# Delta rule: bounds turned on TensorE, corner loads issued ahead of row stores, another order of TensorE's step

## The diff under test

- The bound of a head pair (`worst`, 64 rows) was stored to DRAM and loaded back as one row. It is now transposed by TensorE into PSUM, inside the step's state products, and VectorE reduces it from there.
- On SyncE's queue the corner and diagonal-block loads come straight after the load of `lower_b`, and the stores of `gate` and `q_cols` behind them. The load of the group's blocks (`blocks_l`) is split: three steps' rows ahead, the last step's rows at the end.
- The inverted blocks are no longer negated: the sign is put in when ScalarE transposes the loaded blocks, the diagonal is 1, one store goes out as soon as GpSimd is done, the other after ScalarE's transpose. ScalarE transposes the loaded blocks earlier in its step.
- TensorE's step ends with key-query products, output projection, w product, value transposes; the projection was between full products and key products, and the last two the other way round. VectorE adds the projection before it scales the values.
- In the drain all eight output blocks are loaded into the free `pmat` slots and the last projections read them there, with two PSUM halves in turn. The result is stored in eight pieces, one for each step.

The diff, cut to what these points name:

```diff
@@ -1076,17 +1076,14 @@
 
         def sync_step(z):
             sp, c, s, n, a, m, b1 = nc.sync, z.c, z.s, z.n, z.a, z.m, z.b1
-            if z.check_on:
-                sp.wait_ge(s_worst, c + 1)
-                waited(sp)
-                sp.dma_start(worst_d, worst[0:NI * GROUPS, 0:1]).then_inc(s_tw, 16)
-                sp.wait_ge(s_tw, 32 * c + 16)
-                waited(sp)
-                sp.dma_start(worst_row[:], worst_d.rearrange("p o -> o p")).then_inc(s_tw, 16)
             if z.kq_on:
                 sp.wait_ge(s_pm, nth(a - 1, 2))
                 waited(sp)
                 load_decay(sp, c + 1 + (s + 1) // NS, (s + 1) % NS)
+            if z.sub_on and s % 4 == 2:
+                sp.wait_ge(s_subx, z.group + 1)
+                waited(sp)
+                sp.dma_start(dinv_d[0, z.group], blocks_x[:]).then_inc(s_st_x, 16)
             if z.out_on:
                 sp.wait_ge(s_y, nth(n))
                 sp.wait_ge(s_st_y, nth(n - 1, 16))
@@ -1100,29 +1097,14 @@
                                  gamma_d.rearrange("(c h) (b s) t -> c s h b t", h=HP, b=B)[z.cm, z.sm, h][None]
                                  .to_broadcast([DH, B, P])).then_inc(s_ld_gam[z.sm % 2], 16)
             if z.sub_on and s % 4 == 2:
-                sp.wait_ge(s_neg, z.group + 1)
+                sp.wait_ge(s_turned, z.group + 1)
                 waited(sp)
-                for j, src in ((0, blocks_x), (1, blocks_l)):
-                    sp.dma_start(dinv_d[j, z.group], src[:]).then_inc(s_st_x, 16)
+                sp.dma_start(dinv_d[1, z.group], blocks_l[:]).then_inc(s_st_x, 16)
             if z.vg_on:
                 sp.wait_ge(s_inv[1], nth(b1))
                 sp.wait_ge(s_st_low, nth(m, 16))
                 waited(sp)
                 sp.dma_start(lower_b[:], lower_rows(z.cm, z.sm)).then_inc(s_ld_lower, 16)
-                sp.wait_ge(s_gate, nth(m))
-                sp.wait_ge(s_st_gate, nth(m - 1, 16))
-                waited(sp)
-                sp.dma_start(gate_d.rearrange("c p b (s t) -> c s p b t", t=P)[z.cm + 1, z.sm], gate[:, z.sm % 2])\
-                  .then_inc(s_st_gate, 16)
-            if z.kq_on:
-                sp.wait_ge(s_silq, nth(a))
-                sp.wait_ge(s_st_q, nth(a - 1, 16))
-                waited(sp)
-                sp.dma_start(q_cols_d.rearrange("c p b (s t) -> c s p b t", t=P)[c + 2, s], q_cols[:, s]).then_inc(s_st_q, 16)
-                if s == NS - 1:
-                    sp.wait_ge(s_tapk, nth(a))
-                    waited(sp)
-                    load_kq_weights(sp, c + 2)
             if z.sub_on and s % 4 == 2:
                 sp.wait_ge(s_st_x, 32 * (z.group + 2))
             if z.vg_on:
@@ -1135,8 +1117,28 @@
                     part = slice(k * BL, (k + 1) * BL)
                     sp.dma_start(inv_t[part, z.sm % 2, :, part], dinv_d[1, g][mine].rearrange("(i k) r x -> k r i x", k=QB)[k])\
                       .then_inc(s_ld_dinvt[z.sm % 2], 16)
+            if z.vg_on:
+                sp.wait_ge(s_gate, nth(m))
+                sp.wait_ge(s_st_gate, nth(m - 1, 16))
+                waited(sp)
+                sp.dma_start(gate_d.rearrange("c p b (s t) -> c s p b t", t=P)[z.cm + 1, z.sm], gate[:, z.sm % 2])\
+                  .then_inc(s_st_gate, 16)
+            if z.kq_on:
+                sp.wait_ge(s_silq, nth(a))
+                sp.wait_ge(s_st_q, nth(a - 1, 16))
+                waited(sp)
+                sp.dma_start(q_cols_d.rearrange("c p b (s t) -> c s p b t", t=P)[c + 2, s], q_cols[:, s]).then_inc(s_st_q, 16)
+                if s == NS - 1:
+                    sp.wait_ge(s_tapk, nth(a))
+                    waited(sp)
+                    load_kq_weights(sp, c + 2)
             if z.load_y_on:
                 load_y(sp, z)
+            if z.kq_on and s % 4 == 3:
+                sp.wait_ge(s_st_low, nth(a - 1, 16))
+                sp.wait_ge(s_st_x, 32 * (z.next_group + 1))
+                waited(sp)
+                load_blocks(sp, lower_d[c + 1, s - 3:s], 0)
             if z.vg_on:
                 sp.wait_ge(s_silv, nth(m))
                 sp.wait_ge(s_st_v, nth(m - 1, 16))
@@ -1169,22 +1171,31 @@
                 sp.dma_start(r_norm_d.rearrange("c (s t) n -> c s t n", t=P)[c + 2, s], r_norm[:, s]).then_inc(s_st_k, 16)
                 if s % 4 == 3:
                     sp.wait_ge(s_st_low, nth(a, 16))
-                    sp.wait_ge(s_st_x, 32 * (z.next_group + 1))
                     waited(sp)
-                    src = lower_d[c + 1, s - 3:s + 1]
-                    sp.dma_start(blocks_l[:], src.rearrange("q i e -> (q i) e")[:, 0:BL * P]
-                                 .rearrange("i (r y) -> i r y", y=P)[:, :, 0:BL]).then_inc(s_ld_blocks, 16)
+                    load_blocks(sp, lower_d[c + 1, s:s + 1], 3)
+
+        def load_blocks(sp, src, q):
+            n = src.shape[0]
+            sp.dma_start(blocks_l[q * QB * NI:(q + n) * QB * NI], src.rearrange("q i e -> (q i) e")[:, 0:BL * P]
+                         .rearrange("i (r y) -> i r y", y=P)[:, :, 0:BL]).then_inc(s_ld_blocks, 16)
 
         def load_y(sp, z):
-            sp.wait_ge(s_op, nth(z.n))
+            if z.drain:
+                if z.s == 0:
+                    sp.wait_ge(s_o, nth(z.n - 1))
+            else:
+                sp.wait_ge(s_op, nth(z.n))
             if not z.fill:
                 sp.wait_ge(s_st_y, nth(z.n - AHEAD, 16))
             if z.check_on:
                 sp.wait_ge(s_check, z.c + 1)
             waited(sp)
             if z.check_on or z.fill:
-                sp.dma_start(w_o[:], wo_d[0 if z.fill else z.c]).then_inc(s_wo, 16)
-            sp.dma_start(y_in[:], y_d.rearrange("c p b (s t) -> c s p b t", t=P)[0 if z.fill else z.c, z.s]).then_inc(s_ld_y, 16)
+                sp.dma_start(w_kq[:, 0, :] if z.drain else w_o[:], wo_d[0 if z.fill else z.c])\
+                  .then_inc(s_ld_last if z.drain else s_wo, 16)
+            sp.dma_start(pmat[:, z.s, 0:B, :] if z.drain else y_in[:],
+                         y_d.rearrange("c p b (s t) -> c s p b t", t=P)[0 if z.fill else z.c, z.s])\
+              .then_inc(s_ld_last if z.drain else s_ld_y, 16)
 
         def gpsimd_masks(pool):
             g = nc.gpsimd
...
@@ -1226,7 +1237,7 @@
             if piece == 0:
                 pool.wait_ge(s_turn, z.group + 1)
                 waited(pool)
-                then(g.memset(diagonal(blocks_x), -1.0))
+                then(g.memset(diagonal(blocks_x), 1.0))
             for j in SUB_SPLIT[piece]:
                 m = BL - 1 - j
                 prod = block_prod[:, 0:m * j].rearrange("p (i x) -> p i x", x=j)
...
@@ -1417,9 +1428,7 @@
                 x.activation(k_cols[:], k_cols[:], ACT.Silu).then_inc(s_silk, 1)
             if z.sub_on and s % 4 == 2:
                 act.wait_ge(s_subx, z.group + 1)
-                x.activation(blocks_l[:], blocks_x[:].rearrange("p i x -> p x i"), ACT.Copy, scale=-1.0).then_inc(s_turned, 1)
-                act.wait_ge(s_turned, z.group + 1)
-                x.activation(blocks_x[:], blocks_x[:], ACT.Copy, scale=-1.0).then_inc(s_neg, 1)
+                x.activation(blocks_l[:], blocks_x[:].rearrange("p i x -> p x i"), ACT.Copy).then_inc(s_turned, 1)
             if z.vg_on:
                 if s == NS - 2:
                     act.wait_ge(s_wvg, VGW * (c + 2))
@@ -1444,6 +1453,9 @@
                 x.activation(k_tok[:, s].rearrange("p n j -> p (n j)"), P7[:, :], ACT.Copy).then_inc(s_kc, 1)
                 act.wait_ge(s_tapq, nth(a))
                 x.activation(q_cols[:, s], q_cols[:, s], ACT.Silu).then_inc(s_silq, 1)
+            if z.sub_on and s % 4 == 0:
+                act.wait_ge(s_ld_blocks, (z.group + 1) * 32)
+                x.activation(blocks_x[:], blocks_l[:].rearrange("p j i -> p i j"), ACT.Copy, scale=-1.0).then_inc(s_turn, 1)
             if z.solve_on:
                 low = slice(2 * BL, P)
                 act.wait_ge(s_inv[1], nth(b1))
@@ -1456,10 +1468,6 @@
                 x.preload_act_table_set("natural_log_exp_and_others")
                 act.wait_ge(s_nmax, nth(a))
                 x.activation(log_norm_sq[:], norm_sq[:], ACT.Ln).then_inc(s_ln1, 1)
-            if z.sub_on and s % 4 == 0:
-                act.wait_ge(s_ld_blocks, (z.group + 1) * 16)
-                x.activation(blocks_x[:], blocks_l[:].rearrange("p j i -> p i j"), ACT.Copy).then_inc(s_turn, 1)
-            if z.kq_on:
                 act.wait_ge(s_bias, nth(a))
                 act.wait_ge(s_mask, nth(a))
                 for i in range(NI):
...
@@ -1535,12 +1543,12 @@
             keys_turned(z)
             gate_projection(z)
             full_products(z)
-            out_projection(z)
             key_products(z)
             full_corner(z)
             key_query_products(z)
+            out_projection(z)
+            w_product(z)
             values_turned(z)
-            w_product(z)
 
         def half_products(z):
             pe, t_, n, b1 = nc.tensor, nc.tensor, z.n, z.b1
```

(63 more changed lines are left out.)

## What the kernel has to compute

```python
q, k, v = (silu(causal_conv(xn @ W.T, w, b)) for each of the three)   # 4 taps, per channel
k = k / max(norm(k), 1e-12)
alpha, beta, g = sigmoid(xn @ Wa.T + ba), sigmoid(xn @ Wb.T + bb), silu(xn @ Wg.T + bg)
for t in range(1024):                       # state S of 64 x 64 for each head and sequence
    upd = v[t] - alpha[t] * (S @ k[t])
    S = clip(alpha[t] * S + beta[t] * outer(upd, k[t]), -5, 5)
    y[t] = S @ q[t]
x = x + (y * g) @ Wo.T + mixture_of_experts(xn)
```

## Baseline

| what | value |
|---|---|
| time, median of 3 (lowest to highest) | 2847.59 us (2838.71 to 2857.29) |
| time of the profiled execution; its span | 2842.73 us; 2841.1 us |
| TensorE busy (matmuls), share of the span | 2111.6 us, 74% |
| VectorE, ScalarE, GpSimd busy | 64%, 54%, 37% |
| TensorE's mean granted clock | 0.834 of full |
| DMA moved, mean rate | 288.63 MB, 102 GB/s |
| matmuls of a step's first products (L1556) | 52.2 us busy, 159.8 us idle just before them |

### Profiler output for the unedited kernel

How to read it: one execution, slowest core, us unless ns; L and a number is a source line. 1 busy time by engine, 2 the same in 40 slices (tenths; PEclk the granted TensorE clock), 3 DMA queues, 4 the chain that set the end, 5 groups by cost and what they waited for, 6 DMA issues and landing times.

```text
span 2841.1 us, 56860 instructions
## 1 busy us (share of the span) xinstructions
PE 2111.6 (74%) x19725; PEld 1702.3 (60%) x19725; DVE 1827.9 (64%) x2822; ACT 1541.1 (54%) x3075; POOL 1063.1 (37%) x1408
## 2 busy tenths in 40 slices
PE   3378777777777356888887887887887887887782
PEld 1255555555555244777776776776776776776672
DVE  6897898888761255666676666676665666665331
ACT  2166556657546355565665565666665665664220
POOL 0033343433433023543551552652551652562410
PEclk9799989989989557788888888898888897888765
DMA  3000000000001545665665665666576676765422
GB/s 102 0 1 1 1 1 1 1 1 1 1 1 38 123 100 134 162 155 154 175 169 139 163 162 143 165 163 159 157 160 149 159 168 151 164 154 144 106 67 68
DMA packets 664214, 288.63 MB, mean 102 GB/s; under 512 B 220898, under 2 KB 648882, under 8 KB 663858
## 3 DMA queue, kind: packets, MB, share of 16 engines
q1 hardware_dynamic: 663858, 284.33, 41.2%
HBM read 141.66 MB, written 142.65 MB: 100 GB/s over the span
## 4 chain that ended last, share of the span: by engine, by line
PE 29%; DVE 22%; issue 11%; DMA 11%; ACT 10%; SPq 9%; POOL 6%; POOLq 0%; ACTq 0%; DVEq 0%
DVE prod L643 6%; DMA corner<-dinv_d 5%; PE psum L1520 5%; PE psum L1570 4%; POOL blocks_x L1235 3%; DVE attn L645 3%; POOL block_prod L1233 3%; PE psum L499 2%; PE psum L480 2%; PE psum L1567 2%; PE psum L471 2%; DMA dinv_d<-blocks_l 2%; SPq L1133 2%; PE psum L1596 2%; DMA worst_d<-worst 1%
## 5 line engine op out<-in xcount | busy, mean ns | idle before, releaser
L280 POOL TENSOR_TENSOR moe_sum<-moe_sum,weighted 128x512 f32<-128x512 f32 x128 | 258.1, 2016 | 493.9 <-ACT weighted L355 491.6
L499 PEld LDWEIGHTS psum<-w_all,hidden 128*128 128x128 f32 x2048 | 253.4, 195 | 76.4 <-issue 75.4
L480 PE MATMUL psum<-xn2T,w_all 128*128 128x512 f32 x512 | 265.5, 632 | 37.4 <-ACT hidden L339 37.4
L499 PE MATMUL psum<-w_all,hidden 128*128 128x128 f32 x2048 | 254.7, 279 | 15.4 <-ACT hidden L339 15.4
L1235 POOL TENSOR_TENSOR blocks_x<-blocks_x,block_prod 128x30 f32<-128x30 f32 (+14 forms) x480 | 248.9, 519 | 39.7 <-POOL block_prod L1233 2.4
L1253 POOL TENSOR_TENSOR rhs<-k_tok,neg_gamma 128x512 f32<-128x512 f32 x64 | 67.8, 1059 | 483.4 <-PE psum L1570 483.0
L1233 POOL TENSOR_TENSOR block_prod<-blocks_l,blocks_x 128x30 f32<-128x30 f32 (+14 forms) x480 | 226.1, 471 | 36.4
L339 ACT ACTIVATE hidden<-psum,b_t 128x512 f32<-128x512 f32 x256 | 173.0, 691 | 67.3 <-PE psum L480 66.4
L1520 PE MATMUL psum<-xn2T,w_kq 128*128 128x262 f32 x448 | 174.4, 556 | 35.8 <-DVE pmat L1935 35.8
L1570 PE MATMUL psum<-rhs,inv_t 128*128 128x64 f32 x1024 | 195.7, 374 | 0.0
L1570 PEld LDWEIGHTS psum<-rhs,inv_t 128*128 128x128 f32 x1024 | 195.3, 292 | 0.0
(11 more groups left out here) (258 smaller groups left out, 5217.7 us busy)
## 6 DMA issues: line engine op xcount, KB each, us to landing
decay<-g_d SPq DMA_DIRECT2D x65, 512.0 KB, 8.9
lower_d<-lower SPq DMA_DIRECT2D x64, 512.0 KB, 3.9
lower_b<-lower_d SPq DMA_DIRECT2D x64, 512.0 KB, 5.6
y_in<-y_d SPq DMA_DIRECT2D x73, 256.0 KB, 3.3
q_cols_d<-q_cols SPq DMA_DIRECT2D x64, 256.0 KB, 5.5
k_rows_d<-k_tok SPq DMA_DIRECT2D x64, 256.0 KB, 3.3
gamma<-gamma_d SPq DMA_DIRECT2D x128, 128.0 KB, 4.5
v_gate_d<-gate SPq DMA_DIRECT2D x64, 256.0 KB, 5.8
```

The lines of the kernel that those rows point to most:

```text
L280: g_.tensor_tensor(moe_sum[:], moe_sum[:], weighted[:, n % 2], ALU.add).then_inc(s_acc, 1)
L480: t_.matmul(H1_BANKS[u % 3][:, :], w1_all[:, e, k * P:(k + 1) * P], xn2T[:, m * GTOK:(m + 1) * GTOK], start=True, stop=True).then_inc(s_h1, 1)
L499: last = t_.matmul(bank[:, i * P:(i + 1) * P], hidden[:, e % 3, k, i * P:(i + 1) * P], w2_all[:, e * HT + k, :], start=(k == 0), stop=(k = ...
```

## Timing with the edit

Change in run time: -4.1%.

The changed kernel takes 2729.26 us (median of 4 runs, 2726.16 to 2736.09) against 2847.42 us before: a ratio of 0.9587, 95% interval 0.9550 to 0.9624. That is 118 us less. The profiled execution's span fell from 2841.1 to 2730.1 us, 111 us. One run of the kernel before beside two of the experiments was in a slower state (2875.66 us at a granted clock of 0.749) and is left out of every median here.

A forecast was written before the change was run, and what follows sets the result against it. It took the delta-rule stage's serial steps as the bound, with TensorE waiting for corner loads and the clip verdict. Gains of 40 + 38 + 25 + 35 + 25 = 163 us gave 2685 us, range 2620 to 2750.

The forecast's parts named there:

- five gains: Terms summed over the kernel: corner loads 40, turned bounds 38, blocks 25, drain 35, TensorE's clock 25 us.
- the clock's 25 us: TensorE's granted clock, averaging 0.834 of full, may rise with less idle; 25 us allowed, the least certain term.
- the 38 us that were counted: Turned bounds: about 38 of the 42.8 us that TensorE's full products wait for VectorE's copies would go.
- that last round trip: The last verdict's round trip, counted with the drain and split output store in some 35 us.
- Counted at 35 us with the last verdict: Drain: eight loads of 2.94 us in turn issued together; with split output store and last verdict's round trip, some 35 us.
- the first failed step: Corner loads ahead of the row stores: 1.6 us sooner, w_cols the next bound, 0.8 us in 52 waits, about 40 us.
- the second failed step: Blocks: the second negation, 1.06 us, and a store issue leave the chain in some 15 groups, about 25 us.
- called about neutral: TensorE's step order: moving the output projection behind the key-query products was claimed to be about neutral.
- the way to a slower time: Late projection's VectorE addition delays next first products, ScalarE's transposed blocks the full corner: 2 us a step, about 2900 us.

## Afterwards

### Why the prediction was right in its range and wrong in two of its terms

The forecast was 2685 us with 2620 to 2750 as its range, a sum of five gains of 163 us in all; the kernel came to 2729 us, a gain of 118 us, inside the range. The gain came mainly from the verdict and the drain, and with them from a shorter busy time of TensorE; the terms for the corner loads and the blocks brought less than they were counted for. That the time still fell inside the range is in part luck: the range left 65 us for terms that fail, and the clock's 25 us, for which no working was given, came out near its size.

The main cause is that the clip verdict, for which the bounds of 64 rows are brought into one row, no longer goes through DRAM. Put alone into the kernel before, the turned bounds took it from 2835.69 to 2787.03 us, 49 us by the medians and 52 by the ratio. With the bounds sent through DRAM again in the changed kernel, and TensorE's waits for the turned row left out as they were before, it rose from 2729.26 to 2771.22 us, 42 us. In the first step of each head pair VectorE had waited for the row, 40.2 us in 8 waits, with the copies that TensorE's full products need behind it in its program. In one such step with the round trip put back, the store took 6.47 us and the load of the row of 64 numbers 2.41 us. With the bounds alone transposed on TensorE, its wait for those copies fell from 42.8 to 5.3 us, the 38 us that were counted; the first step fell from 32.7 to 26.4 us (mean of 8 pairs), and the last verdict came 0.40 us behind its scan instead of 9.15. The forecast put that last round trip down to the drain. The steps alone fell by 46 us, from 1638.0 to 1592.1, so the term was somewhat undersized. What is not told apart is SyncE's queue, which had also waited for the store to land, 41.0 us in 7 waits, with every later DMA start behind it.

For a DMA that GpSimd issues, the Trainium skill, page "DMA: Bandwidth & Descriptors", section "Anatomy of one DMA — SWDGE (gpsimd) path", gives a fixed cost of about 2 us, most of it in the completion. The two transfers here were issued by SyncE: the load's 2.41 us is near that figure and the store's 6.47 us three times as much, and no run shows where in a transfer the time goes.

The drain was the second part. Counted at 35 us with the last verdict, it measured 29 us in the trace from the verdict to the end (56.9 to 27.6 us) and 9 us at the verdict. With the old drain and final store alone put back, the kernel took 2748.85 us, 20 us more by the medians; in that execution the steps ahead of the drain, the same in both, happened to be 13 us shorter.

The corner loads, which bring the inverted diagonal blocks for a step's first products, were the first failed step. They were to be issued 1.6 us sooner and worth 0.8 us in each of 52 waits, 40 us, because the wait for `w_cols` would come next; the rows that were read leave 1.0 us up to that bound, not 0.8. They were issued 2.5 us sooner by the median and 1.7 by the mean, and put behind the row stores again they cost 23 us, 2752.77 against 2729.26. What limited them was not `w_cols`: TensorE waited 3.6 us for it in all, in 6 waits, and in the step read from the trace it was ready 2 us before the first products could start. They did not land earlier by as much: the landing was 9.0 us behind the full products' end with the loads in front and 9.2 us with them behind (means). Issued right behind the 512 KB load of `lower_b`, the corner loads took 5.0 us to land instead of 3.8 us (medians), and their issues on the queue stretched, in that step to 4.72 us where one of the kernel before has 1.41. From the full products' end to the next step's first products, the mean was 9.91 us with the loads in front and 10.08 us with them behind. That the two transfers hold each other up is argued from these times; no run took `lower_b` away. Nor is it shown where the 23 us come from: TensorE's idle gaps in the steps were 253.0 us with the loads in front and 256.1 us behind, so hardly any waiting was removed. In the two traces its busy time differs, 1309 against 1344 us at a mean granted clock of 0.86 against 0.84, but the trace with the loads behind is of that kernel's slowest run.

The blocks were the second failed step, and the larger one. One negation less (1.06 us) and a store issued earlier were to give 25 us over some 15 groups; with the old negation and the joint stores put back, the kernel was not slower but took 2705.49 us. The store that the step's corner load waits for shows why nothing was gained in front of that load: it went out 1.2 us sooner behind ScalarE's transpose (means of 16, 0.6 and 1.8 us), and then took 6.0 us to land, not 4.2 us (medians), closer behind the gamma loads. From the transpose to the landing it was 6.9 us in the changed kernel and 6.2 us with the old handling (means). The time saved ahead of the transfer was spent in it. That this handling costs anything is not settled, since the intervals overlap.

The order of TensorE's step was called about neutral. With the old order the kernel took 2717.14 us, so it is neutral or slightly bad. The shift is plain in the waits: the corner wait is 46 us smaller with the new order, the waits for `full_prod` and `q_cols` 43 us larger, and the sum of all gaps is the same, 253.0 and 253.8 us. Of the way to a slower time that the forecast named, one half did show: that the blocks' transposition on ScalarE would delay the full corner. That wait rose from 4.9 to 35.8 us. But with the transposition alone moved back the kernel took 2733.89 us, no less, since the wait came back at the corner load and at `w_cols`. The other half, that VectorE's addition of the projection would hold back the next first products, does not stand among the longer waits of the changed kernel.

The clock's 25 us, the least certain term, is near what the traces show, but it can't be had apart from the rest. From the first to the last of the steps' first products, TensorE's busy time fell from 1337 to 1309 us with the same matmuls and eight small transposes more, and the mean granted clock rose from 0.84 to 0.86. With the turned bounds alone the busy time was 1324 us, so about half of this came with them. The long waits became fewer: TensorE's waits of 4 us or more in this stretch fell from 20 to 10, and over the 5 us behind one of them the granted clock was 0.50 before and 0.51 after (means), the lower of its levels, 1.2 GHz. These microseconds are contained in the times of the other parts.

What stays open: the parts undone one by one cost 42 (bounds), 23 (corner loads) and 20 us (drain), 85 us, and the others gave nothing or took a little back, while the whole is 118 us. With the bounds at the 49 us that they bring alone and the drain at the trace's 29 us, the three come to 101 us. The remaining 17 us are not accounted for; the steps of two executions with the same instructions in them differed by 13 us.

### What to carry to other kernels

A few numbers that go through DRAM only to change their layout cost two dependent transfers, and an engine that waits for them holds back all that its program has behind the wait; turn such numbers on an engine that passes there anyway, and the whole round trip leaves the path. A load or a store issued sooner is only worth what lands sooner: look at the time from issue to landing in both traces, since a place close behind another transfer can go with a slower landing, as here 5.0 instead of 3.8 us. A wait that shrinks after a reordering is a gain only if the sum of the waits shrinks with it.

### What the runs showed of the hardware that was not expected

The time of the same transfer changed with where in the step it was issued: the 512 KB store of `blocks_x` took 2.7 us in the median when it was issued together with the other store and 7.0 us when it was issued earlier in the step. The 256 KB store of `gate` took 5.8 us ahead of the corner loads and 2.5 us behind them. The issue of the corner loads, 0.6 us each at its median, took up to 5.6 us on SyncE's queue in the changed kernel, up to 2.4 us before.

TensorE's clock fell within a step. In a head pair's first step of the changed kernel the granted clock was 0.96 over 6 us, nearly the upper of its levels, 2.4 GHz; at the end of that stretch TensorE stood 1.97 us without work ahead of the full corner, and over the next 6 us the granted clock was 0.50, the lower level, 1.2 GHz. First the windows (after the times come the busy times with counts of TensorE's matmuls, its weight loads, VectorE, ScalarE and GpSimd, then the granted clock, the DMA share and GB/s), then the timeline of two groups of 16 matmuls of the same shape, one in each.

```profile
1521.00:1527.00 6.00, 3.76 (x38) 2.69 (x38) 4.90 (x10) 5.34 (x7) 0.02 (x1) 0.96 0.29 70
1527.00:1533.00 6.00, 5.71 (x40) 5.34 (x40) 0.76 (x2) 4.71 (x12) 1.53 (x6) 0.50 0.99 210
```

```profile
1522.71 1.11 PE L1689 MATMUL psum<-corner,lower_b 64*64 64x64 f32 x16
...
1527.29 1.94 PE L1726 MATMUL psum<-inv_t,full_prod 64*64 64x64 f32 x16 [1.97 <-ACT full_prod L1462]
```

The group behind the wait took 1.94 us instead of 1.11, so this wait of 2 us was followed by slower products as well. Not every such wait was: over the 5 us behind the 29 waits of 1.5 to 2 us in the steps of the changed kernel the granted clock averaged 0.66, between the two levels.
